# One GpSimd DMA and one small copy moved further back in the queue: the padding rows of a routed table

## The chip, the core and the metric

The kernel runs on one core of a Trainium2 chip. A core has five engines, each of which takes its own instructions in order: TensorE (PE in the rows; its weight loads are PEld), VectorE (DVE), ScalarE (ACT), GpSimd (POOL) and SyncE (SP, which here only issues DMAs). They meet through semaphores. 16 DMA engines move all data between HBM and the on-chip memory, whoever issued the transfer. The metric is the time of one execution on the device, in microseconds (us), lower is better.

## What the reference computes

```python
def reference(x, Wq, Wk, Wv, shared_gate, shared_up, shared_down, gate_w, up_w, down_w, router_w, routing_bias):
    # x: (8, 512, 256)
    x = x + attention(layernorm(x))          # one head, causal, width 256
    x = x + ffn(layernorm(x))
    return x

def ffn(x):
    shared = down(silu(gate(x)) * up(x))                 # 256 -> 512 -> 256, every token
    probs = sigmoid(x @ router_w.T + routing_bias)       # 8 experts
    scores, indices = top_k(probs, 2); scores /= scores.sum()
    # each token goes through its two experts, each 256 -> 512 -> 256, weighted by the scores
    return shared + sum_over_experts(w[t, e] * down_e(silu(gate_e(x)) * up_e(x)))
```

All is float32. The kernel reaches that accuracy with pairs of 16-bit numbers: a high part and a low part (the rest), three matmuls for each product.

## The kernel before

**Stages.** The eight batches of 512 tokens go through attention one after the other, with the shared feed-forward network of earlier batches and the routing set between. The first half of the time (up to about 250 us) is that mixture. In the second half the routed experts are computed from a table in HBM.

**The table.** `rows` is a buffer in HBM with one region of 4224 rows for each expert and a spare one (nine regions). A row has 265 words: the normalised token (high and low part), its token number, and nine weights. Batch after batch GpSimd writes token rows into the regions (`scatter`, line 767, indirect DMAs). Each region begins with 128 padding rows, zeros with a token number that points behind the output. `zero_rows()` (line 775) writes the padding of all nine regions with one DMA of 1192.5 KB. Its source is the first 265 words of each partition of `xrow[0]`, which VectorE has set to zero and GpSimd has numbered in the first 2 us. Its completion is the semaphore `rows_zero`.

**Who waits for `rows_zero`.** `xrow[0]` is afterwards the staging tile of batch 0, so whoever writes to it first waits: `put_idx(0)` on GpSimd (line 754, it copies four columns of token numbers to the tile), `xn2_high(0, 0)` on ScalarE (line 948, output `xrow`), and `weights(0)` on VectorE. `put_idx(1)` waits too, and SyncE ahead of the first read of the table, near 260 us.

**GpSimd's queue.** The order on each engine is written out by hand. GpSimd alone computes reciprocal standard deviations (`rstd1`, `rstd2`, line 713), the low parts of the normalised tokens (`xn_low`, line 726, awaited by the transpose of that batch), and the low parts of the weights (`w_low`, line 743), where piece g frees one of two staging buffers for weight load g + 2.

**SyncE's queue** around the place, with `w_load` a weight piece of 384 KB (line 392), `x_load` a batch of 512 KB (line 384), `xn_transpose` a DMA transpose of normalised tokens (line 402) and `p_transpose(b, q)` a DMA transpose of the softmax rows of block q of batch b (line 423):

```python
            xn_transpose(1)
            w_load(2)
            w_load(3)
            p_transpose(0, 0)
            x_load(4)
            p_transpose(0, 1)
            p_transpose(0, 2)
            p_transpose(0, 3)
            xn_transpose(2)
```

TensorE's `pv(0, 0, 1)` and `pv(0, 1, 2)` (line 2332) wait for `p_transpose(0, 0)` and `p_transpose(0, 1)`; between them stands `v_product(1, 1, 2)` (line 2379), and behind them the scores of batch 1 (line 2402).

Of the kernel before, what the change touches and what calls it, by code (L numbers as in the profile page):

```python
# [119 lines left out]
def build(nc, x, wq_t, wk_t, wv, w_all, router, bias, out):  # L120
    with ExitStack() as ctx:
# [197 lines left out]
        def scattered(b):  # L319

            return ROWS_PER * (b // 2 + 1)
# [44 lines left out]
        def blk(t3):  # L366
            return t3.rearrange("p (n d) -> p n d", n=NB)

        def w_ap(j, part, off, n):
            at_ = part * WJ + off  # L370
            if isinstance(j, int):
                return w[:, j * (2 * WJ) + at_:j * (2 * WJ) + at_ + n]
            return w[:, :].bitcast(U8)[:, ds(j * (4 * WJ) + 2 * at_, 2 * n)].bitcast(F16)
# [286 lines left out]
        def _(pool):  # L660
# [54 lines left out]
            def rstd1(b):  # L715
                rstd_of(0, ln1, b, rstd1_rdy, xn_put, 1)

            def rstd2(b):
                rstd_of(1, ln2, b, rstd2_rdy, xn2_put, 2)

            def xn_low(b):

                if b >= B:
                    return
                pool.wait_ge(xn_hi, b)
                cc.tensor_tensor(xnrow[:, :].rearrange("p (n c) -> p n c", n=NB)[:, :, D:2 * D], blk(xn32[:, :]),
                                 xnrow[:, :].rearrange("p (n c) -> p n c", n=NB)[:, :, 0:D],
                                 ALU.subtract).then_inc(xn_lo, 1)

            def xn2_low(b, h2):  # L730

                if b < 0:
                    return
                pool.wait_ge(xn2_hi, 2 * b + h2 + 1)
                r0 = xrow[b % 2][:, :].rearrange("p (n c) -> p n c", n=NB)[:, 2 * h2:2 * h2 + 2]
                cc.tensor_tensor(r0[:, :, D:2 * D], blk(xn32b)[:, 2 * h2:2 * h2 + 2], r0[:, :, 0:D],
                                 ALU.subtract).then_inc(xn2_lo, 1)

            def w_low(g):

                j, c = divmod(g, CHUNKS)
                pool.wait_ge(w_hi, g + 1)
                cc.tensor_tensor(w_ap(j, 1, c * CH, CH), wst[:, (g % 2) * CH:(g % 2 + 1) * CH],  # L743
                                 w_ap(j, 0, c * CH, CH), ALU.subtract).then_inc(w_lo, 1)

            def put_idx(b):

                if b < 0:
                    return
                if b < 2:  # L750
                    pool.wait_ge(rows_zero, 16)
                else:
                    pool.wait_ge(rows_in[b % 2], scattered(b - 2))
                cc.tensor_copy(xrow[b % 2][:, :].bitcast(I32).rearrange("p (n c) -> p n c", n=NB)[:, :, D],
                               tokidx[:, b * NB:(b + 1) * NB]).then_inc(idx_put, 1)
# [15 lines left out]
            def zero_rows():  # L771

                pool.wait_ge(c_dve, 1)
                pool.wait_ge(c_pad, 1)
                cc.dma_start(rows.rearrange("(e r) c -> r e c", e=E + 1)[0:P],
                             xrow[0][:, 0:RW].bitcast(I32).unsqueeze(1).to_broadcast([P, E + 1, RC])
                             ).then_inc(rows_zero, 16)
# [15 lines left out]

            rstd1(0)
            rstd1(1)
            zero_rows()
            rstd1(2)
            xn_low(1)
            w_low(0)
            put_idx(0)  # L800
            w_low(1)
            xn_low(2)
            rstd1(3)
            w_low(2)
            w_low(3)
            rstd2(0)
            w_low(4)
            w_low(5)
            xn2_low(0, 0)
            xn2_low(0, 1)  # L810
# [1971 lines left out]
```

## Time and profile before

| | before |
|---|---|
| time, median of 3 runs | 555.17 us (552.07 to 555.23) |
| the profiled execution: time | 555.94 us |
| its span, first to last instruction | 554.2 us |
| busy in the span: PE, DVE, ACT, POOL | 514.1, 320.5, 306.9, 282.8 us |
| DMA queues, share of 16 engines over the span: q1 (issued by SP), q0 (issued by GpSimd) | 44.0%, 20.2% |
| mean granted TensorE clock | 0.989 of full speed |

A busy TensorE is not a TensorE at its peak, since matmuls are pipelined. What a wait is worth is therefore read where it ends, in the chain of work that ended last, and not from these shares. Times within the span count from its first instruction.

### The profile page before, as it was taken

What the parts mean: (1) busy time and instruction counts of PE and PEld (TensorE: products, weight loads), DVE (VectorE), ACT (ScalarE), POOL (GpSimd) and SP (SyncE); (2) the same over time, 40 slices, a digit from 0 to 9 for tenths busy, and PEclk for the clock granted to TensorE, in tenths of its full rate; (3) what the DMA queues carried; (4) which work ended last, traced back from release to release, by engine and by line L of the source; (5) the groups of instructions that cost most, each with busy time, mean ns of one, the idle gap of its engine ahead of it and who ended that gap; (6) DMA issues with size and microseconds to landing.
All of it is one profiled execution on the core that took longest, in us unless ns stands there. A gap on an engine that the chain in (4) does not pass through costs nothing.

```text
span 554.2 us, 14832 instructions
## 1 busy us (share of the span) xinstructions
PE 514.1 (93%) x4757; PEld 424.6 (77%) x4757; DVE 320.5 (58%) x908; ACT 306.9 (55%) x581; POOL 282.8 (51%) x238
## 2 busy tenths in 40 slices
PE   3798998899989999999988999999999999999992
PEld 3466776688877878888757788888897888988881
DVE  4778999689978787978635333333342333333330
ACT  3889896678777857665233344433443343444341
POOL 3547776758676765865024234443443434434444
PEclk9899999899999999999999999999999999999998
DMA  8698766969594966444476665855946447345443
GB/s 270 178 202 176 178 165 112 179 180 190 173 202 128 197 169 138 116 145 141 115 149 89 92 98 76 98 74 66 106 64 93 71 65 97 49 71 78 60 59 38
DMA packets 139350, 68.54 MB, mean 124 GB/s; under 512 B 114608, under 2 KB 132336, under 8 KB 139280
## 3 DMA queue, kind: packets, MB, share of 16 engines
q1 hardware_dynamic: 126128, 48.84, 44.0%
q0 software_dynamic: 13152, 18.76, 20.2%
q8 instruction: 44, 0.72, 0.6%
q14 instruction: 26, 0.21, 0.1%
HBM read 19.46 MB, written 23.08 MB: 77 GB/s over the span
## 4 chain that ended last, share of the span: by engine, by line
PE 58%; DMA 12%; DVE 11%; SPq 6%; issue 5%; POOL 4%; ACT 1%; another core or an unknown queue 0%; POOLq 0%; ACTq 0%; DVEq 0%
PE bank L2226 24%; PE bank L2250 12%; PE bank L2559 4%; PE bank L2332 3%; DMA out<-phl,wm 3%; PE bank L2402 3%; PE bank L2576 3%; PE bank L2357 3%; POOL out L871 2%; PE bank L2637 2%; PE bank L2379 2%; DMA out<-p,wm 2%; DMA v<-xnrow 2%; DMA xn2t<-xrow 2%; DMA x<-x 2%
## 5 line engine op out<-in xcount | busy, mean ns | idle before, releaser
L2226 PE MATMUL bank<-xn2t,w 128*128 128x256 f16 x1608 | 184.5, 273 | 1.7 <-DVE th L1662 1.3
L2226 PEld LDWEIGHTS bank<-xn2t,w 128*128 (+1 forms) x1608 | 155.3, 98 | 23.5 <-DVE th L1662 2.3
L1662 DVE SCALAR_TENSOR_TENSOR th<-th,bank 128x512 f32<-128x512 f32 x83 | 56.8, 684 | 73.7 <-ACT th L998 67.9
L2250 PE MATMUL bank<-w,h 128*128 (+1 forms) x768 | 91.0, 273 | 0.9 <-DVE x L1694 0.9
L998 ACT ACTIVATE th<-bank 128x512 f32<-128x512 f32 x83 | 49.4, 595 | 69.5 <-PE bank L2226 61.4
L2250 PEld LDWEIGHTS bank<-w,h 128*128 128x128 f16 x768 | 74.5, 98 | 10.0 <-issue 1.0
L871 POOL DMA_INDIRECT out<-p,wm x28 | 44.3, 1584 | 65.4 <-ACT p L1331 28.0
L1479 DVE TENSOR_TENSOR h<-th,h 128x512 f16<-128x512 f32 (+1 forms) x69 | 47.1, 683 | 37.2 <-ACT h L948 35.6
L948 ACT ACTIVATE h<-th 128x512 f16<-128x512 f32 (+1 forms) x69 | 42.9, 622 | 44.9 <-DVE th L1662 38.4
L767 POOL DMA_INDIRECT rows<-xrow,sidx x56 | 57.1, 1020 | 16.6 <-issue 13.3
L743 POOL TENSOR_TENSOR w<-wst,w 128x768 f16<-128x768 f32 x32 | 52.6, 1645 | 18.3 <-ACT w L948 17.7
L871 POOL DMA_INDIRECT out<-phl,wm x24 | 37.6, 1566 | 37.3 <-DMA out<-tt,wm 13.1
L871 POOL DMA_INDIRECT out<-tt,wm x12 | 19.1, 1595 | 44.7 <-ACT tt L1341 18.6
L2226 PE MATMUL bank<-w 128*128 128x256 f16 x288 | 34.6, 281 | 0.0
L2559 PE MATMUL bank<-w,ptr 128*128 x144 | 33.0, 379 | 0.0
L948 ACT ACTIVATE wst<-wst 128x768 f32<-128x768 f32 x36 | 30.1, 835 | 4.3 <-DMA wst<-w_all 4.3
L2226 PEld LDWEIGHTS bank<-w 128*128 128x128 f16 x288 | 28.6, 101 | 4.4
L2332 PE MATMUL bank<-v,ptr 128*128 128x256 f16 x240 | 29.7, 273 | 2.1 <-DMA ptr<-phl 1.1
L948 ACT ACTIVATE w<-wst 128x768 f16<-128x768 f32 x36 | 30.1, 839 | 0.5
L713 POOL TENSOR_TENSOR rstd<-ve,halves 128x4 f32<-128x4 f32 x16 | 16.9, 1061 | 26.2 <-DVE ve L1499 23.1
L2332 PEld LDWEIGHTS bank<-v,ptr 128*128 128x128 f16 x240 | 23.0, 98 | 6.9 <-DMA ptr<-w 1.4
L2357 PE MATMUL bank<-xnt,wm 128*128 128x512 f16 x84 | 21.1, 400 | 6.7 <-DVE xnt L1479 5.0
(187 smaller groups left out, 789.8 us busy)
## 6 DMA issues: line engine op xcount, KB each, us to landing
wst<-w_all SPq DMA_DIRECT2D x36, 384.0 KB
x<-x SPq DMA_DIRECT2D x8, 512.0 KB, 6.4
out<-x SPq DMA_DIRECT2D x8, 512.0 KB
rows<-xrow POOLq DMA_DIRECT2D x1, 1192.5 KB, 7.6
rows<-xrow,sidx POOLq DMA_INDIRECT x56
out<-p,wm POOLq DMA_INDIRECT x28
xn2t<-rows SPq DMA_TRANSPOSE x26
wm<-rows SPq DMA_DIRECT2D x26, 9.0 KB, 2.8
```

The source lines that it names most:

```text
L743: cc.tensor_tensor(w_ap(j, 1, c * CH, CH), wst[:, (g % 2) * CH:(g % 2 + 1) * CH], w_ap(j, 0, c * CH, CH), ALU.subtract).then_inc(w_lo, 1)
L767: cc.indirect_dma_start(rows, bass.IndirectOffsetOnAxis(ap=sidx_of(b)[:, m:m + 1], axis=0), xrow[b % 2][:, n * RW:(n + 1) * RW].bitcast(I3 ...
L871: cc.indirect_dma_start(out, bass.IndirectOffsetOnAxis(ap=index, axis=0), part, None, compute_op=ALU.add).then_inc(y_out, 16)
L948: return a.activation(o, i, ACT.Copy, scale=scale)
L998: a.activation(th[:, half * 512:(half + 1) * 512], G[half][:, :], *gate_fn(t)).then_inc(f_tanh, 1)
L1479: return d.tensor_tensor(o, full, hi, ALU.subtract)
L1662: d.scalar_tensor_tensor(out=tb, in0=tb, scalar=1.0 / WS if by_silu(t) else 0.5 / (WS * WS), in1=U[half][:, :], op0=ALU.mult, op1=ALU.mult ...
L2226: ins = mm(dst, w_ap(j, ws, m * MAT + k * I + (2 * half + i) * P, P), moving(ms * KD + k), start=(cnt == 0), stop=(cnt == 3 * KD - 1))
L2250: ins = mm(o[:, a * D:(a + 1) * D], hb[:, (hs * KI + i) * TT + a * P:(hs * KI + i) * TT + (a + 1) * P], w_ap(j, ws, 2 * MAT + i * D, D), s ...
L2332: ins = mm(PV_BANK[q // 2][:, (q % 2) * D:(q % 2 + 1) * D], ptr[:, off + (ps * (q + 1) + kb) * P:off + (ps * (q + 1) + kb + 1) * P], v[:, ...
L2357: ins = mm(T_BANK[m][:, :].rearrange("p (n r) -> p n r", r=P), wm[:, (ws * KD + k) * D + m * P:(ws * KD + k) * D + (m + 1) * P], xn4(b)[:, ...
L2559: ins = mm(o[:, :], xs_t[:, c * P:(c + 1) * P], w_ap(j, ws, m * MAT + kk * I, I), start=(cnt == 0), stop=(cnt == 3 * KD - 1))
```

## The change

Two calls move in GpSimd's hand-written order; nothing is added or removed, and no other engine's order changes. `zero_rows()` goes from behind the second reciprocal standard deviation to behind the second weight subtraction `w_low(1)`. `put_idx(0)`, which waits for it, goes from behind `w_low(0)` to behind the fifth, `w_low(4)`.

```diff
             rstd1(0)
             rstd1(1)
-            zero_rows()
             rstd1(2)
             xn_low(1)
             w_low(0)
-            put_idx(0)
             w_low(1)
+            zero_rows()
             xn_low(2)
             rstd1(3)
             w_low(2)
             w_low(3)
             rstd2(0)
             w_low(4)
+            put_idx(0)
             w_low(5)
             xn2_low(0, 0)
             xn2_low(0, 1)
```

GpSimd's queue before, from the second reciprocal standard deviation to the sixth weight subtraction (semaphores it waits for in brackets; L775 is `zero_rows`, L754 is `put_idx(0)`):

```order
L713 TENSOR_TENSOR rstd<-ve,halves 128x4 [waits xn0_dve,xn_put,ln1]
L775 DMA rows<-xrow 128x9x265 [waits c_pad,c_dve]
L713 TENSOR_TENSOR rstd<-ve,halves 128x4 [waits xn_put,ln1]
L726 TENSOR_TENSOR xnrow<-xn,xnrow 128x4x256 [waits xn_hi]
L743 TENSOR_TENSOR w<-wst,w 128x768 [waits w_hi]
L754 COPY xrow<-tokidx 128x4 [waits rows_zero]
L743 TENSOR_TENSOR w<-wst,w 128x768 [waits w_hi]
L726 TENSOR_TENSOR xnrow<-xn,xnrow 128x4x256 [waits xn_hi]
L713 TENSOR_TENSOR rstd<-ve,halves 128x4 [waits xn_put,ln1]
L743 TENSOR_TENSOR w<-wst,w 128x768 [waits w_hi] x2
L713 TENSOR_TENSOR rstd<-ve,halves 128x4 [waits ln2]
L743 TENSOR_TENSOR w<-wst,w 128x768 [waits w_hi] x2
```

The DMA stands there ahead of the subtractions, the copy between the first two of them. The same stretch of GpSimd's queue in the changed kernel:

```order
L713 TENSOR_TENSOR rstd<-ve,halves 128x4 [waits xn_put,ln1]
L726 TENSOR_TENSOR xnrow<-xn,xnrow 128x4x256 [waits xn_hi]
L743 TENSOR_TENSOR w<-wst,w 128x768 [waits w_hi] x2
L775 DMA rows<-xrow 128x9x265 [waits c_pad,c_dve]
L726 TENSOR_TENSOR xnrow<-xn,xnrow 128x4x256 [waits xn_hi]
L713 TENSOR_TENSOR rstd<-ve,halves 128x4 [waits xn_put,ln1]
L743 TENSOR_TENSOR w<-wst,w 128x768 [waits w_hi] x2
L713 TENSOR_TENSOR rstd<-ve,halves 128x4 [waits ln2]
L743 TENSOR_TENSOR w<-wst,w 128x768 [waits w_hi]
L754 COPY xrow<-tokidx 128x4 [waits rows_zero]
L743 TENSOR_TENSOR w<-wst,w 128x768 [waits w_hi]
```

The DMA has passed one reciprocal, one token subtraction and two weight subtractions; the copy has passed the second to the fifth weight subtraction and what stands between them.

## Rows read from the trace of the kernel before

**Rows 1.** Chain that ended last, 20 to 60 us: start, length, what.

```profile
27.10 0.61 DVE mx L1729
27.72 5.72 DMA ptr<-w
...
33.48 0.83 PE bank L2332 x6
```

**Rows 2.** Timeline of GpSimd: start, length, instruction, idle before and releaser.

```profile
13.95 1.29 POOL L775 DMA_DIRECT2D rows<-xrow  x1
17.71 1.03 POOL L713 TENSOR_TENSOR rstd<-ve,halves 128x4 f32<-128x4 f32 x1 [2.47 <-ACT xn L976]
...
22.99 0.19 POOL L754 COPY xrow<-tokidx 128x4 int32<-128x4 int32 x1
23.14 1.65 POOL L743 TENSOR_TENSOR w<-wst,w 128x768 f16<-128x768 f32 x1
29.82 2.13 POOL L726 TENSOR_TENSOR xnrow<-xn,xnrow 128x1024 f16<-128x1024 f32 x1 [5.03 <-ACT xnrow L948]
...
42.77 1.65 POOL L743 TENSOR_TENSOR w<-wst,w 128x768 f16<-128x768 f32 x1
45.02 1.65 POOL L743 TENSOR_TENSOR w<-wst,w 128x768 f16<-128x768 f32 x1 [0.60 <-ACT w L948]
```

**Rows 3.** Line 775 alone: from issue to landing.

```profile
DMA to landing us min/median/max: 7.6/7.6/7.6
```

**Rows 4.** DMA queues, 15.5 to 20 us: packets, MB, share of 16 engines.

```profile
q0 software_dynamic: 301, 1.22, 88.1%
q1 hardware_dynamic: 1, 0.00, 0.0%
```

**Rows 5.** Busy time by stretch; the last three columns are PEclk, DMA share, GB/s.

```profile
20.00:22.00 2.00, 2.00 (x16) 1.40 (x15) 0.99 (x2) 1.66 (x3) 2.00 (x2) 1.00 0.02 4
26.50:31.00 4.50, 4.50 (x30) 2.59 (x28) 3.79 (x14) 4.41 (x10) 1.18 (x1) 1.00 0.91 278
31.00:32.00 1.00, 1.00 (x12) 0.89 (x10) 0.58 (x2) 1.00 (x3) 1.00 (x2) 1.00 3.18 252
32.00:33.00 1.00, 0.69 (x7) 0.37 (x4) 0.66 (x1) 1.00 (x2) 1.00 (x2) 1.00 0.22 5
```

**Rows 6.** Timeline of SyncE's DMA issues, 20 to 36 us.

```profile
24.12 1.05 SPq L392 DMA_DIRECT2D wst<-w_all  x2
25.87 1.18 SPq L423 DMA_TRANSPOSE ptr<-phl  x1
```

**Rows 7.** Timeline of TensorE at the two softmax products of batch 0.

```profile
30.89 0.49 PE L2332 MATMUL bank<-v,ptr 128*128 128x256 f16 x3
...
33.48 0.83 PE L2332 MATMUL bank<-v,ptr 128*128 128x256 f16 x6 [0.79 <-DMA ptr<-w]
```

**Rows 8.** Timeline of ScalarE at its next weight piece and its next exponential.

```profile
32.53 0.86 ACT L948 ACTIVATE wst<-wst 128x768 f32<-128x768 f32 x1
...
36.40 0.34 ACT L1041 ACTIVATE bank<-bank,nm 128x128 f32<-128x128 f32 x1 [2.13 <-DVE nm L1736]
```

**Rows 9.** Timeline of ScalarE at the first write to the staging tile.

```profile
45.95 0.63 ACT L948 ACTIVATE xrow<-w 128x512 f16<-128x512 f32 x1
```

**Rows 10.** Timeline of TensorE at its three longest waits behind the first load.

```profile
16.70 1.89 PE L2357 MATMUL bank<-xnt,wm 128*128 128x512 f16 x4 [5.03 <-DVE xnt L1479]
...
100.38 0.76 PE L2297 MATMUL bank<-rw,xn2t 128*128 128x8 f16 x24 [1.98 <-DMA xn2t<-xrow]
...
286.72 1.47 PE L2576 MATMUL bank<-w,v 128*128 x12 [2.26 <-DMA v<-xnrow]
```

**Rows 11.** Busy time by stretch, as rows 5: behind two of those waits.

```profile
101.00:103.00 2.00, 2.00 (x19) 1.56 (x16) 1.82 (x4) 1.59 (x3) 0.55 (x1) 0.67 1.08 223
103.00:105.00 2.00, 2.00 (x11) 1.41 (x10) 1.90 (x8) 0.10 (x1) 1.84 (x2) 0.50 0.79 154
...
286.00:288.00 2.00, 1.28 (x12) 1.12 (x13) 0.65 (x2) 1.11 (x2) 0.00 (x0) 1.00 0.79 116
```

## The prediction

> **What bounds the kernel now.** I read the chain of waits first, then the timelines of the engines that stand on it, and last the DMA load around the two places of the change. Near the change the chain runs from a maximum on VectorE through the DMA transpose that SyncE issues at 27.72, and 5.72 us later back to TensorE, for the second softmax product of batch 0 [rows 1]. So a DMA is on the path there, and TensorE idles 0.79 us for it [rows 7]. The product ahead of it, at 30.89, has no idle time noted: its transpose, issued at 25.87, had landed in time [rows 6, 7].
>
> The DMA that the change moves is in another state. GpSimd issues it at 13.95 [rows 2] and it lands 7.6 us later [rows 3]. Its packets take 88.1% of 16 engines over 4.5 us, which is 3.96 us of all 16 engines, and SyncE's queue q1 moves one packet in that time [rows 4]: the padding rows have the DMA engines to themselves. Behind them, from 20 to 22 us, the DMA share is 0.02 [rows 5]. No wait that I see in that stretch ends with a DMA: the product at 16.70 waited for VectorE, the reciprocal at 17.71 for ScalarE [rows 2, 10]. **The place it leaves is free; the place it goes to is not.** From 26.5 to 31 us the DMA share is 0.91 [rows 5], with two weight pieces (24.12), the transposes of 25.87 and 27.72 and a batch of tokens between in SyncE's queue [rows 1, 6].
>
> **The DMA's old place.** Taking it away frees 1.29 us of GpSimd at 13.95 and 3.96 us of DMA engines. GpSimd then idled 2.47 us anyway, for ScalarE [rows 2], and nobody else used the DMA engines [rows 4]. Gain: nothing.
>
> **GpSimd's own time.** The copy of 0.19 us leaves its place ahead of the second weight subtraction, which starts at 22.99 instead of 23.14 and ends near 24.6 (23.14 + 1.65 - 0.15). The DMA's issue then takes 1.29 us, to 25.9. Behind it stands the next token subtraction, which waits for ScalarE until 29.82, with 5.03 us of idle time as cover [rows 2]. The copy at its new place, behind the subtraction that starts at 42.77 and ends at 44.42, takes 0.19 us out of 0.60 us of idle time [rows 2]. Cost: nothing; if the cover were gone, 1.29 and 0.19 us.
>
> **The new waits on the padding.** Issued at 24.6, the DMA lands at 32.2 by its old 7.6 us, and at 36.2 if another 3.96 us of work got in its way. The copy now asks for it at 44.4, the first ScalarE write to the tile at 45.95 [rows 9]. At least 8 us are left, so the subtraction queued behind the copy isn't held. Cost: nothing.
>
> **The transposes.** Here the change costs. The old padding, 3.96 us of full use that ended by 20 us, began by 16.0, some 2 us behind its issue [rows 2, 4], so the new one begins near 26.5. From there the engines have to fit 3.96 us of padding into a stretch where q1 leaves 9% of 4.5 us to 31 us, which is 0.40 us, and nothing from 31 to 32 [rows 5]. What doesn't fit, 3.96 - 0.40 = 3.56 us, pushes back what q1 still has to do before the second product: one bound is that the second transpose lands 3.56 us later. The other bound comes from how it landed before. From 31 to 32 us the packets' times add up to 3.18 times what 16 engines have, and from 32 to 33 only 0.22 [rows 5]: a few packets were held, the data was through by about 32.1, and TensorE was released at 33.48, so some 1.4 us of the 5.72 us were a hold-up of a few packets. It may not come again when the transposes run 3 us later; then the delay is 3.56 - 1.4 = 2.2 us. Below nothing it can't go: q1 gets no engine earlier than now. I take the middle, 2.9 us, since no row says whether the hold-up belongs to the transposes or to the moment.
>
> The product of 30.89 will wait too, but it doesn't add: both transposes stand in one queue, and what counts is when the second is there. ScalarE's weight piece at 32.53 loads in the same queue, ahead of both transposes. If it also came up to 3.56 us later, ScalarE would have it by 36.1 and be done by 37.8 with its two passes; its next exponential started at 36.40 after 2.13 us of idle time, and moves to 39.3 with the delay of 2.9 [rows 8]. Covered.
>
> **What is late next.** The second product is on the chain without slack [rows 1]: VectorE adds its result before it takes the maxima of batch 1, ScalarE's exponentials follow these, and the transposes of batch 1 follow those. So 2.9 us there are 2.9 us at the end, unless a later wait changes its length. Sum: 555.94 + 2.9 = 558.8 us for a profiled execution like this one. That one stood 0.77 us above the median of the runs, so I say 558.1 us for the median, 0.5% slower. A change within 1% (5.55 us) is about what a measurement of this kernel can't tell from none.
>
> On a page's price: the Trainium skill, in "DMA: Bandwidth & Descriptors", section "Anatomy of one DMA — SWDGE (gpsimd) path", gives a GpSimd DMA about 2.0 us plus its bytes over 436 GB/s. For 1.22 MB that estimate is 2.8 us of movement and 4.8 us in all, where the trace shows 3.96 and 7.6; the measurement decides. By the page the delay would be 1.0 to 2.4 us and the median near 556.9 us.
>
> **Rivals.**
> *Hidden (0.22).* The transposes get through beside the padding. For it: a transpose's packets are small, and from 32 to 33 us the engines are nearly idle (0.22), so padding that is served last would find 0.78 us there and more later [rows 5]; nobody needs it before 44.4. Against it: the padding is issued at 24.6, before both transposes of 25.87 and 27.72 [rows 1, 6]. If q1 loses nothing, only TensorE's old 0.79 us remain: 555.2 us.
>
> The same page, section "Queues, rings and completion order", says that a DMA engine takes turns packet by packet between the queues that have work. No row here shows single turns. By it the padding is neither ahead nor behind but mixed in, and since q1 has more packets per engine left than the padding, nearly all padding would be through before the second transpose; that speaks against this rival.
>
> *Slower, by a fallen clock (0.16).* The mechanism: two waits of TensorE close together, ahead of the products of 30.89 and 33.48, after which the clock is granted at half. The trace has both outcomes: behind the wait of 1.98 us that ended at 100.38 the granted clock was 0.67 and then 0.50 over 4 us, behind the one of 2.26 us that ended at 286.72 it stayed at 1.00 [rows 10, 11]. The price from these rows is 0.33 x 2 + 0.50 x 2 = 1.66 us. The two new waits add up to 0.79 + 3.56 = 4.35 us with one product between, more than either of these two. With the whole 3.96 us of delay it gives 3.96 + 1.66 = 5.6, so 560.8 us. It decides where the clock reads below 1.00 between 33 and 40 us.
>
> *Not slower, by a wait that shortens later (0.10).* A shift of all engines by 2 to 3 us moves them against the clock's drops: if the drop at 101 to 105 us doesn't come, 1.66 us are back. With the padding mostly hidden that ends at 553.5 us, with the delay of 2.9 us at 556.4.
>
> *The change doesn't do what it says (0.02).* The copy finds the padding not landed and holds GpSimd. That needs 20 us from issue to landing where 7.6 were seen [rows 3].
>
> **How the numbers follow.** My forecast, a delay of 2.2 to 3.6 us, has 0.50: 557.4 to 558.7 us, with 558.1 in the middle. The range takes in the hidden case and the clock case and the spread of the runs shown (552.07 to 555.94 us): 552.5 to 561.5 us. Slower by over 1% means above 560.7 us: the clock case for most of its weight, and a delay that grows further down, 0.16. Faster by over 1% means below 549.6 us, which no case reaches by itself: 0.03. Within 1%: 0.81.
>
> **What would show each step.** Right: the GpSimd issue at about 24.6, its landing between 32 and 37, the DMA share near 1 from 26.5 through 33, the second product at 35.7 to 37.1 instead of 33.48 with a wait for the DMA that is longer than 0.79 us, a new wait ahead of the first product, the copy with no wait for the DMA, and the scores of batch 2 and what follows late by about the same. Wrong: the second product still near 33.5 (hidden), a clock below 1.00 in the slices behind it, or a delay there that is gone by 60 us, which would mean that the chain had slack that I didn't see.

## The result and the profile after

| | before | after |
|---|---|---|
| median of 10 runs each | 553.09 us (551.34 to 555.23) | 559.95 us (555.72 to 563.57) |
| ratio | | 1.0128, 95% interval 1.009 to 1.0165 |
| profiled execution: time, span | 555.94, 554.2 us | 560.9, 559.1 us |
| its mean granted clock | 0.989 | 0.982 |

The changed kernel is 1.3% slower by this measurement, 6.9 us. Measured twice more below, the same kernel gave 1.0105 and 1.0044, so the price is positive each time, and its size is known less well than the first interval says. A ratio leaves out runs more than 1.5% above the fastest of the same kernel. The plain averages of the runs that count are 7.1, 3.1 and 3.0 us apart in the three measurements.

TensorE comes to this place earlier or later from one execution to the next (29.3 to 32.9 us in the traces compared here), so times are not compared as they stand, but from the moment at which TensorE is ready for the first softmax product of batch 0 (its start less the idle time before it). Where the product waits, this moment is the modelled end of the matmuls before it. A product that doesn't wait starts 0.16 us before that end (with the copy alone at 29.86, where 28.56 + 1.46 = 30.02), so the local delays of runs with a wait come out 0.16 us too small. Chain that ended last in the changed kernel, 20 to 60 us, which answers to [rows 1]: start, length, what.

```profile
24.80 8.77 DMA ptr<-phl
33.57 0.14 issue
33.70 0.80 PE bank L2332 x3
34.50 2.53 PE bank L2379 x12
37.03 0.66 PE bank L2332 x6
```

Before, the chain went through the second transpose. Now it goes through the **first**, which lands 8.77 us after its issue, and then through TensorE without another wait. TensorE's timeline, as [rows 7]:

```profile
27.21 1.47 PE L2379 MATMUL bank<-wvs,w 128*128 128x256 f16 x12
28.52 1.46 PE L2357 MATMUL bank<-w,wm 128*128 128x512 f16 x6
33.70 0.80 PE L2332 MATMUL bank<-v,ptr 128*128 128x256 f16 x3 [3.72 <-DMA ptr<-phl]
34.29 2.74 PE L2379 MATMUL bank<-wvs,w 128*128 128x256 f16 x12
36.85 0.83 PE L2332 MATMUL bank<-v,ptr 128*128 128x256 f16 x6
```

The first product waits 3.72 us for its transpose. The second has no idle time noted; what makes it late is the product between, 2.74 us where the same 12 matmuls ahead of the wait take 1.47. Busy time by stretch says why, as [rows 5] (the last three columns are clock, DMA share, GB/s):

```profile
26.50:29.00 2.50, 2.50 (x20) 1.70 (x18) 2.23 (x11) 2.44 (x5) 0.24 (x1) 1.00 1.05 392
29.00:31.50 2.50, 0.98 (x5) 0.25 (x3) 1.90 (x3) 2.50 (x6) 2.50 (x2) 1.00 1.04 186
...
34.00:36.00 2.00, 2.00 (x11) 1.34 (x10) 0.00 (x0) 0.00 (x0) 1.08 (x1) 0.50 1.25 290
```

From 26.5 to 31.5 us the DMA engines are full, and behind the wait the clock reads 0.50, 1.2 instead of 2.4 GHz. From ready to the second product it takes 36.85 - (33.70 - 3.72) = 6.87 us, against 33.48 - 30.89 = 2.59 before [rows 7]: a **local delay of 4.28 us**.

The traces' records of landings split this delay. They are counted from the start of the six matmuls ahead of the first product, at 29.59 before and at 28.52 here. The first transpose lands 5.5 us later than before (33.57 against 29.15), the second 2.9 us later (35.30 against 33.43). The second product then starts 1.55 us after its transpose has landed, at 36.85, since the slow product stands ahead of it.

GpSimd's timeline and the padding's landing, as [rows 2, 3]:

```profile
23.32 1.28 POOL L775 DMA_DIRECT2D rows<-xrow  x1
28.76 2.12 POOL L726 TENSOR_TENSOR xnrow<-xn,xnrow 128x1024 f16<-128x1024 f32 x1 [4.15 <-ACT xnrow L948]
...
47.74 0.19 POOL L754 COPY xrow<-tokidx 128x4 int32<-128x4 int32 x1
48.29 1.65 POOL L743 TENSOR_TENSOR w<-wst,w 128x768 f16<-128x768 f32 x1 [0.36 <-ACT w L948]
```

```profile
DMA to landing us min/median/max: 10.0/10.0/10.0
```

The padding lands at 33.3, 14 us before the copy asks for it, and GpSimd idles behind the issue and behind the copy. Neither is a cost. Who moved data from 29 to 31 us, as [rows 4]:

```profile
DMA packets 131, 0.35 MB, mean 174 GB/s; under 512 B 52, under 2 KB 52, under 8 KB 131
...
q0 software_dynamic: 79, 0.33, 96.0%
q1 hardware_dynamic: 52, 0.01, 7.8%
```

In these 2 us the two queues move 79 packets of padding and 52 of the transpose, in the second of them 41 and 40. But a packet of padding is 4240 bytes and one of the transpose 256, so the transpose gets 0.01 MB in 2 us. Ahead of that, from 27.5 to 29 us, it is 136 packets of padding and a single one of queue q1. SyncE's own issue of it slows as well, 2.32 us where it took 1.18 [rows 6]:

```profile
24.80 2.32 SPq L423 DMA_TRANSPOSE ptr<-phl  x1
...
28.56 1.65 SPq L423 DMA_TRANSPOSE ptr<-w  x1
```

### The profile page after: what moved, and what is told of

It is laid out like the page before. It is cut to its first block, busy times and chain, and to the rows that moved or that the text cites. A ratio compares the mean times of both kernels' runs of the same rounds, so it can differ in the third digit from the quotient of the medians.

```text
span 559.1 us, 14832 instructions
## 1 busy us (share of the span) xinstructions
PE 517.0 (92%) x4757; PEld 426.4 (76%) x4757; DVE 318.8 (57%) x908; ACT 307.2 (55%) x581; POOL 283.9 (51%) x238
## 4 chain that ended last, share of the span: by engine, by line
PE 53%; DMA 15%; DVE 11%; issue 7%; SPq 5%; POOL 4%; ACT 2%; another core or an unknown queue 1%; POOLq 0%; ACTq 0%; DVEq 0%
PE bank L2226 21%; PE bank L2250 11%; PE bank L2559 4%; DMA out<-phl,wm 4%; PE bank L2332 3%; DMA out<-p,wm 3%; PE bank L2357 3%; POOL out L871 3%; PE bank L2379 3%; DMA ptr<-phl 3%; PE bank L2402 2%; PE bank L2576 2%; DMA v<-xnrow 2%; PE bank L2637 2%; DMA x<-x 1%
## 5 line engine op out<-in xcount | busy, mean ns | idle before, releaser
L2226 PE MATMUL bank<-w 128*128 128x256 f16 x288 | 36.1, 288 | 1.6 <-DVE th L1662 1.6
L948 ACT ACTIVATE xnrow<-xn 128x512 f16<-128x512 f32 (+2 forms) x26 | 17.8, 684 | 17.4 <-DMA v<-xnrow 7.1
```

What stands on the lines that cost most here:

```text
L948: return a.activation(o, i, ACT.Copy, scale=scale)
L2226: ins = mm(dst, w_ap(j, ws, m * MAT + k * I + (2 * half + i) * P, P), moving(ms * KD + k), start=(cnt == 0), stop=(cnt == 3 * KD - 1))
```

## The experiments

Theory T: the padding meets the first softmax transpose of batch 0, TensorE waits for that one, and its clock falls behind the wait. Rivals: the loss goes with the bytes moved; it comes from later events; the copy costs. "Ratio" is against the kernel before on the same chip.

**Once more as it is** (no edit).

> The changed kernel as it is, for a second trace. Theory T (turns): the DMA engines serve one packet of each queue in turn, so the 256-byte packets of the first transpose of batch 0 each wait behind a 4240-byte packet of padding; TensorE waits some 3.7 us for the first product at 30 to 34 us, its clock falls to 0.50 behind that wait, and both come again: ratio 1.009 to 1.017. Theory L (later luck): part of the 6.9 us comes from events that don't repeat, such as ScalarE's 3.1 us wait at 215.5 in the first trace; then this trace lacks it and its span is 1 to 2 us shorter, with the wait at 30 us unchanged.

Ratio 1.0105 (1.0052 to 1.0158). It rests on five runs of the changed kernel, and their plain average is only 3.1 us (0.55%) above that of the kernel before. The wait, 3.16 us, and the clock came again:

```profile
33.06 0.80 PE L2332 MATMUL bank<-v,ptr 128*128 128x256 f16 x3 [3.16 <-DMA ptr<-phl]
36.09 0.82 PE L2332 MATMUL bank<-v,ptr 128*128 128x256 f16 x6
```

```profile
33.00:36.00 3.00, 2.94 (x15) 2.07 (x16) 0.00 (x0) 0.12 (x1) 2.01 (x2) 0.51 1.45 180
```

Local delay: 36.09 - 29.90 - 2.59 = 3.60 us. Here the second transpose landed at 35.70, 3.4 us later than before by the same count, and the second product started 0.39 us behind it. ScalarE's later wait of 3.1 us didn't come again, and neither did the drop of the clock near 101 us that the kernel before has in its trace [rows 11]. This one execution spans 551.4 us, less than the one of before. So later events of 2 to 3 us each differ from one execution to the next, and one pair of traces can't give the end price; medians must.

**The copy alone.**

```diff
             w_low(0)
-            put_idx(0)
             w_low(1)
...
             w_low(4)
+            put_idx(0)
             w_low(5)
```

> The copy behind the fifth weight subtraction, the padding DMA at its old place. Theories T and L: as before, ratio 0.997 to 1.003, no wait of TensorE for the first product and at most 0.8 us for the second. Rival: the copy's new place holds GpSimd or VectorE near 44 us; then a part of the loss stays, ratio above 1.004.

Ratio 1.0011 (0.9981 to 1.0042), as expected: within this interval the copy's move is free, and the loss comes with the DMA's move.

**The wait filled with work.**

```diff
+            fill(14)   # mm(Y[:, :], wvs[:, 0:P], wvs[:, 0:512], start=True, stop=True)
             pv(0, 0, 1)
```

> The changed kernel with 14 matmuls of 128x512 (some 3.0 us, result unused) put into TensorE's wait ahead of the first product. Theory T with the clock as a second price: the granted clock stays at 1.00 from 30 to 45 us, the product of values between the two softmax products takes 1.3 us and not 2.5, the second softmax product starts at 35.3 to 35.7 where its transpose lands, and the time is 1.3 to 1.7 us under the changed kernel, ratio 1.009 to 1.011. Rival: the clock costs nothing, since TensorE would then wait for the second transpose as long; time as the changed kernel within 0.5 us, ratio near 1.0128.

Ratio 1.0024 (0.9994 to 1.0053), better than either side expected. The clock held, the product between took 1.47 us again:

```profile
34.00:36.00 2.00, 2.00 (x16) 1.30 (x15) 0.00 (x0) 0.90 (x2) 2.00 (x2) 1.00 1.59 124
```

```profile
31.55 3.19 PE L2449 MATMUL bank<-wvs 128*128 128x512 f16 x14
34.73 0.49 PE L2332 MATMUL bank<-v,ptr 128*128 128x256 f16 x3
35.05 1.47 PE L2379 MATMUL bank<-wvs,w 128*128 128x256 f16 x12
36.36 0.82 PE L2332 MATMUL bank<-v,ptr 128*128 128x256 f16 x6
```

Local delay with the clock held: 36.36 - 31.55 - 2.59 = 2.22 us. The second transpose landed at 36.29, just ahead of its product, so 2.22 us is what the transposes cost in this trace. It can't simply be taken from the 4.28 and 3.60 us to get the price of the clock: here the padding's last packet started 1.8 us behind the start of the six matmuls ahead of the filling (32.07 - 30.26), in the first trace of the changed kernel 3.5 us (31.98 - 28.52). Within the three traces of the changed kernel (the third is described below) the second transpose lands 2.9, 3.4 and 2.3 us late, and the second product starts 1.55, 0.39 and 1.70 us behind it: the first is the price of the transposes, the second that of the clock up to there. Over the runs counted the mean granted clock is 0.988 here, 0.987 in the kernel before, and 0.983, 0.984 and 0.986 in the three measurements of the changed one.

**Four of nine regions.**

```diff
             rstd1(1)
+            zero_rows(0, 5)
...
-            zero_rows()
+            zero_rows(5, 9)
```

> Five of the nine padding regions written at the old place, four at the new one (two DMAs, the same bytes in all; who waits for the padding waits for both). 4/9 of 3.96 us are 1.76 us of the DMA engines. Theory T: eight packets an engine are through beside the weight pieces, before the first transpose has its turn, so it lands 1.3 to 1.8 us later, within the slack of the first product; TensorE waits under 1 us there, the clock stays at 1.00, second product at most 1.4 us later: ratio 1.000 to 1.003. Rival V (volume): the loss goes with the bytes, 4/9 of 6.9 us, ratio 1.0045 to 1.0065.

Ratio 1.0039 (1.0009 to 1.007), between the two. The first product still waited, 2.04 us, and the clock fell to 0.50 behind it, so T's claim that eight packets an engine would be through in time failed:

```profile
32.09 0.49 PE L2333 MATMUL bank<-v,ptr 128*128 128x256 f16 x3 [2.04 <-DMA ptr<-phl]
32.42 2.37 PE L2380 MATMUL bank<-wvs,w 128*128 128x256 f16 x12
34.58 1.49 PE L2333 MATMUL bank<-v,ptr 128*128 128x256 f16 x6
```

Local delay: 34.58 - 30.05 - 2.59 = 1.94 us. The loss shrinks with the bytes.

**Small packets, issued by ScalarE.**

```diff
             p_high(0, 0)
+            zero_rows()   # act.dma_start of the same bytes
             exp_of(0, 1)
...
             w_low(1)
-            zero_rows()
```

> The changed kernel, but ScalarE issues the padding DMA, behind the first softmax rows of batch 0 (near 25.3 us), so its packets should be rows of 1060 bytes on a queue of its own instead of 4240-byte packets; the copy stays behind the fifth subtraction. The same bytes at the same time. Theory T (turns): a turn of padding is then a quarter as long, so the first transpose's 16 packets an engine wait some 0.05 us each instead of 0.2 to 0.4; it lands within 1 to 2 us of its old time, TensorE waits at most 1 us for the first product and its clock stays at 1.00; the second transpose still has all the padding ahead of it, second product 2 to 3.5 us late. Time under the changed kernel by 1.5 to 3 us, ratio 1.004 to 1.009. Rival V (volume, in order of issue): the first product waits 3 to 4 us as in the changed kernel and the clock falls, ratio 1.009 to 1.016.

Ratio 1.0014 (0.9976 to 1.0052), cheaper than both. The packets were of 1060 bytes, as meant. The DMA queues from 28.5 to 31 us, behind the transpose's issue at 27.31:

```profile
DMA packets 828, 0.88 MB, mean 351 GB/s; under 512 B 0, under 2 KB 828, under 8 KB 828
...
q10 hardware_dynamic: 828, 0.88, 110.2%
```

Not one packet of the transpose moved in that time. Its first one moved at 31.32, 4.02 us behind the start of its issue, where this took 1.99 us in the trace of before. So some 2 us of the stretch are more than that lag, and taking turns packet by packet doesn't explain them; what holds the first packets back, no run shows. TensorE's wait was 1.25 us only, and the clock held:

```profile
34.13 0.49 PE L2340 MATMUL bank<-v,ptr 128*128 128x256 f16 x3 [1.25 <-DMA ptr<-phl]
...
36.05 0.83 PE L2340 MATMUL bank<-v,ptr 128*128 128x256 f16 x6
```

Local delay: 36.05 - 32.88 - 2.59 = 0.58 us, and the time (0.0014 x 553 = 0.8 us) fits it. This doesn't show that small packets are cheaper. The padding also ran earlier against TensorE's work: its last packet started 1.4 us behind the start of the six matmuls (32.86 - 31.42), where it was 3.5 us in the changed kernel. What T says of the waiter and its clock stands; what it says of the queue doesn't hold in general.

**Further back.**

```diff
             w_low(3)
+            zero_rows()   # no longer behind w_low(1)
             rstd2(0)
             w_low(4)
             w_low(5)
+            put_idx(0)    # no longer behind w_low(4)
```

> The padding DMA further back, behind the fourth weight subtraction (issue near 36 us, packets 38 to 42 us), the copy behind the sixth. It meets weight pieces 4 and 5 and the first two transposes of batch 1, whose products start 3 to 5 us after their transposes landed in the trace of before. Theory T with slack: the transposes are late but not waited for; the clock stays at 1.00 there; what is left is a weight piece that ScalarE takes up 0.5 us after landing, up to 1.5 us: ratio 1.000 to 1.004. Rival: any meeting of the padding with transposes costs its 3 to 4 us and the clock, ratio above 1.008.

Ratio 1.0005 (0.9965 to 1.0046). The padding, issued at 34.82, again meets weight pieces and transposes, but transposes that nobody waits for yet: the first two landed at 43.15 and 43.57, and their products start at 44.34 without a wait. It is the meeting with one transpose on the chain that costs, not GpSimd's place as such.

**The wait without the DMA.**

```diff
+            pe.wait_ge(w_lo, 3)
             pv(0, 0, 1)   # zero_rows and put_idx as before the change
```

> The kernel before, padding at its old place, with TensorE made to wait ahead of the first softmax product of batch 0 until the third weight subtraction is done (34.5 us, 3.6 us after the product's old start). No DMA is changed. Theory T: what the change costs is this wait and the fall of the clock behind it, wherever it comes from; the clock reads 0.50 for 3.4 us behind the wait, ratio 1.008 to 1.013 like the change. Rival C (contention further down): the wait costs its own 3 to 4.4 us at most, ratio 1.005 to 1.008, and the rest of the 6 to 7 us comes from the DMA queues behind.

Ratio 1.0074 (1.0041 to 1.0107), mean granted clock 0.983. This lies in the range of rival C and just under that of T; its interval reaches into both.

```profile
35.53 0.82 PE L2332 MATMUL bank<-v,ptr 128*128 128x256 f16 x3 [3.52 <-POOL w L743]
36.14 2.77 PE L2379 MATMUL bank<-wvs,w 128*128 128x256 f16 x12
38.70 0.96 PE L2332 MATMUL bank<-v,ptr 128*128 128x256 f16 x6
```

No DMA was moved, and the same picture appears: a wait of 3.52 us, 12 matmuls in 2.77 us, local delay 38.70 - 32.01 - 2.59 = 4.10 us, and 0.0074 x 553 = 4.1 us at the end. The two agree, but the interval allows 2.3 to 5.9 us at the end, so that the delay passes through one for one is not shown more finely than that.

**The change and the pure delay on one chip** (no new edit).

> The changed kernel once more, on the same chip as the pure delay. Reading D (the end price is the delay of the second softmax product, 4 to 4.6 us in the two traces): ratio 1.006 to 1.009, equal to the pure delay within 0.003. Reading C (the DMA queues behind cost as well): ratio 1.010 to 1.015, above the pure delay by 0.003 or more.

> The pure delay once more: padding at its old place, TensorE held until the third weight subtraction. Both readings: ratio 1.005 to 1.010, a granted clock of 0.50 for 3.4 us behind the wait. It is the yardstick for the changed kernel of the same call.

Ratios 1.0044 (1.0008 to 1.008) and 1.0082 (1.0045 to 1.0119). Reading C asked for a change that costs 0.003 more than the pure delay; here it cost no more. It came out lower than D expected too. In the changed kernel's trace the picture came a third time: a wait of 3.26 us, the product between in 2.76 us, a local delay of 3.82 us. In that of the pure delay the clock did not fall, against the expectation (1.00 from 33 to 36 us):

```profile
32.69 0.50 PE L2332 MATMUL bank<-v,ptr 128*128 128x256 f16 x3 [3.36 <-POOL w L743]
33.03 1.47 PE L2379 MATMUL bank<-wvs,w 128*128 128x256 f16 x12
34.34 0.82 PE L2332 MATMUL bank<-v,ptr 128*128 128x256 f16 x6
```

Local delay: 34.34 - 29.33 - 2.59 = 2.42 us, and this execution was the fastest of its 12 (552.24 us; the median is 557.72). The three ratios of the change average 1.009, 5.1 us; the two of the pure delay 1.0078, 4.3 us. The local delays are 3.9 us on the average of three traces for the change, and 4.10 and 2.42 us for the pure delay. A cost of a microsecond or two further down the queues is not excluded by these numbers.

**The first wait of the kernel before, filled.**

```diff
             first_transposes(0)
+            fill(40)   # mm(Y[:, 0:P], ident[:, :], maskb[:, :], start=True, stop=True)
             t_product(0, 0, 2)
```

> The kernel before with 40 matmuls of 128x128 (some 2.3 us, result unused) behind the first transposes on TensorE, in its wait at 12 to 16 us, which is followed by 3.4 us of half clock in every trace so far. If that wait sets the fall as the one at 30 us did, the clock stays at 1.00 from 15 to 20 us, the first products take 1.7 us less, and the kernel beats both: ratio 0.996 to 0.998. Rival: what follows is bound by ScalarE and VectorE, or the filling is too short to change the clock; ratio 0.999 to 1.002.

Ratio 0.9934 (0.99 to 0.9968), mean granted clock 0.992 against 0.987: more gain than the 1.7 us expected of the clock, and no run shows where the rest comes from. Busy time by stretch, 15 to 19 us; the kernel before read 0.84 and 0.50 there:

```profile
15.00:17.00 2.00, 1.65 (x8) 0.80 (x9) 1.97 (x10) 2.00 (x5) 0.64 (x1) 1.00 0.99 354
17.00:19.00 2.00, 2.00 (x16) 1.34 (x14) 0.84 (x4) 2.00 (x3) 1.43 (x2) 1.00 0.52 176
```

> The kernel before with 60 instead of 40 of the small matmuls (some 3.4 us) in TensorE's first long wait. If the filling works by leaving less idle time, as at 40, the clock stays at 1.00 from 15 to 20 us and the ratio is 0.991 to 0.997; if 60 reach past the point where the first product's input is there (idle time with 40 was 1.05 us, and 20 more take 1.1 us), it starts late by up to 0.5 us and the ratio rises by no more than 0.001. Rival: the gain with 40 was chance; ratio 0.998 to 1.002.

Ratio 0.9974 (0.9943 to 1.0004), mean granted clock 0.991: between the two expectations, and the interval reaches 1.

> The kernel before with 40 small matmuls in TensorE's first long wait, once more, since 40 gave 0.9934 and 60 gave 0.9974. If the gain is the 3.4 us of half clock that no longer follow that wait (1.7 us), and what little else an earlier start brings, the ratio is 0.994 to 0.998 and the mean granted clock 0.99 or more, against 0.987 of the kernel before. Rival: chance, ratio above 0.999.

Ratio 0.9955 (0.9924 to 0.9986), mean granted clock 0.990; in its trace the input came late, the filling ended 4.01 us ahead of the input, and the clock fell all the same:

```profile
11.29 2.40 PE L2449 MATMUL bank<-maskb,ident 128*128 128x128 bf16 x40
17.70 5.26 PE L2357 MATMUL bank<-xnt,wm 128*128 128x512 f16 x12 [4.01 <-DVE xnt L1479]
```

Padding at its old place, and matmuls of no use at the start: with 40 of them this is faster than the kernel before by 0.66% and 0.45%, with 60 by 0.26%. The fall of the clock that the filling is meant to prevent isn't in every execution: in the trace of the second pure delay the wait at this place, 3.40 us and not filled, had none (1.00 from 15 to 21 us).

## Why the prediction was right and wrong

The sign was right, and the median lies in the range. That the median of 559.95 us comes within 2 us of the forecast 558.1 is in part luck: the forecast started from 555.17 us, the median of three runs, and the ten runs of the same kernel have 553.09. The difference is what was forecast, 2.9 us, and the three measurements give 7.1, 5.8 and 2.4 us (ratio less 1, times 553).

- **The old place gives nothing back:** right. In the changed kernel the DMA share is 0.00 from 15 to 21 us: nothing takes up the free slot.
- **GpSimd's own time and the new waits cost nothing:** right. The padding landed at 33.3, within the 32 to 37 I gave, and the copy alone changes nothing beyond its interval.
- **The weight piece on ScalarE is covered:** right; ScalarE idled 5.61 us before its next exponential instead of 2.13 [rows 8].
- **The second transpose lands 2.2 to 3.56 us late:** right in its sum, with luck in the parts. In the three traces of the changed kernel it lands 2.9, 3.4 and 2.3 us late. The hold-up of a few packets did not come again: before, 13 of the 16 landings that the trace records for it came by 31.93 and the last at 33.43; here all 16 come within 0.1 us. But the data itself came 3.8 to 4.9 us later, more than the 3.56 us I allowed, and I took off only half of the hold-up. The two misses offset each other.
- **"The product of 30.89 will wait too, but it doesn't add":** this is the step that failed. The first transpose was pushed back more than the second, 5.5 us against 2.9 in the first trace, so the long wait of TensorE, 3.2 to 3.7 us, stood ahead of the first product. Behind that wait the clock fell in all three traces, the product between took 2.59 to 2.76 us instead of 1.47, and the second product started 0.4 to 1.7 us behind its transpose instead of right behind it. I had no term for this in the sum; I had it as a rival, with a price of 1.66 us and a chance of 0.16. The price was about right, and the chance too low: with the wait filled with work the clock held and the ratio fell to 1.0024. A row that spoke for the fall was in my hands: of the three waits in [rows 10] only those of about 2 us were compared, and the one of 5.03 us, behind which the clock of the kernel before read 0.50 from 17 to 19 us, was left aside though the new waits came nearer to it.
- **The delay reaches the end one for one:** not contradicted, and not shown finely. The change has 3.9 us locally and 2.4 to 7.1 us at the end; the pure delay 4.10 us in one trace and 2.42 in the other, and 4.3 us at the end on the average. In single traces later events of 2 to 3 us hide it.

On the Trainium skill's two places: with "DMA: Bandwidth & Descriptors", section "Anatomy of one DMA — SWDGE (gpsimd) path", I worked out a delay of 1.0 to 2.4 us as an estimate; the 2.2 and 2.3 us of two traces fall in that range and in mine, the 2.9 and 3.4 us of the two others in mine alone. Its section "Queues, rings and completion order", turns packet by packet, agrees with 41 against 40 packets from 30 to 31 us in the changed kernel, and not with 136 against one from 27.5 to 29 us there, nor with the 828 against none when ScalarE issued the padding.

What stays open: how large the price is between 2.4 and 7.1 us, why the three measurements of one kernel differ by more than their intervals (two of them just fail to overlap), and what holds the first transpose's packets back. Later drops of the clock differ between the traces of the changed kernel (near 107 and 222 us in the first, near 545 us in the second), but the third has no 3 us from 40 to 547 us below 0.95 and took 561.81 us. So such drops alone don't explain the differences between executions; that chance does is not shown.

## What to carry to other kernels

A bulk transfer that nobody waits for still has a price: that of the small transfer on the chain that it meets. Ask what is in the queues at the new place, and for each of those transfers how long after landing it is used; move bulk to where that slack is large, as behind the fourth subtraction. And a wait of TensorE can cost more than itself, since the clock can fall behind it. Ask what matmuls of no use would give there: 14 of them in the new wait brought the ratio from 1.0105 (0.55% by plain averages) to 1.0024 on one chip.

## What the runs showed of the hardware that was not expected

- While the padding moved, SyncE's issue of one small transpose took 2.32, 2.33 and 1.39 us in the three traces of the changed kernel, instead of 1.18.
- The same bytes left GpSimd's queue in 4240-byte packets and ScalarE's in 1060-byte packets.
- Behind waits of 2.04 to 3.72 us ahead of the first softmax product the clock read 0.50 or 0.51 in five traces. In one trace of the pure delay a wait of 3.36 us had no fall behind it (1.00 from 33 to 36 us): the length of the wait alone doesn't decide.
